# A decoder layer on one core: bias on VectorE, exp between the tanhs, x split two blocks ahead, maxima rows in two transfers

## What was changed

The bias of the output projection is added to the residual by VectorE instead of GpSimd, behind the first four value rows. The transposes and the join of the query and key weights stand between the groups of cross-attention keys, with their loads ahead; x is split two blocks ahead of its use. On ScalarE the first exp of the tile before stands between the two tanhs. VectorE makes the low part of the first cross-attention queries ahead of the first maximum. The rows of maxima are laid out so that two transfers carry them instead of four, they stand two chunks behind their last chunk instead of four, 46 chunks stand ahead of the first exp instead of 40, and the last four projections of later queries stand behind the rows.

```diff
--- before.py
+++ after.py
@@ -132,7 +132,7 @@
         ctx.enter_context(nc.psum_tensor("scores_kept", [P, T], F32))
         pj = [ctx.enter_context(nc.psum_tensor(f"pj{i}", [P, BLK], F32)) for i in range(4)]
 
-        loaded = {n: sem(f"loaded_{n}") for n in ("x0", "x1", "ctx0", "ctx1", "ctx2", "ctx3", "wqk", "wvo", "wco",
+        loaded = {n: sem(f"loaded_{n}") for n in ("x0", "x1", "ctx0", "ctx1", "ctx2", "ctx3", "wqk", "wvo", "wco", "b_o",
                                                   "b", "mask", "mask_rows", "xn", "ctx_rows")}
         ready = sem("product_ready")
         taken_by_dve = sem("product_taken_by_dve")
@@ -146,14 +146,19 @@
         parts_out = sem("parts_out")
         ones_set = sem("ones_set")
         dve_step = sem("dve_step")
+        x_biased = sem("x_biased")
         B_K3_MADE, MASK_MADE = 2, 7
 
         keys = [(a, min(BLK, S2P - a)) for a in range(0, S2P, BLK)]
 
-        groups = [("ck", h, a, n) for a, n in keys for h in range(KD)]
-        CK = len(groups)
-        groups += [("turn_q", 0, 0, BLK), ("turn_k", 0, 0, BLK), ("turn_v", 0, 0, BLK)]
+        ck_groups = [("ck", h, a, n) for a, n in keys for h in range(KD)]
+        CK = len(ck_groups)
+        groups = ck_groups[0:4]
+        groups += [("turn_q", 0, 0, BLK), ("turn_k", 0, 0, BLK)]
+        groups += ck_groups[4:6]
         groups += [("join_qk", 0, 0, BLK), ("vectors", 0, 0, BLK)]
+        groups += ck_groups[6:]
+        groups += [("turn_v", 0, 0, BLK)]
         groups += [("q", h, 0, BLK) for h in range(KD)]
         groups += [("join_vo", 0, 0, BLK), ("bias_vo", 0, 0, D)]
         groups += [("q", h, a * BLK, BLK) for a in range(1, NB) for h in range(KD)]
@@ -180,23 +185,24 @@
             sp.dma_start(w["ck"][:, :, :], s.w_ck).then_inc(loaded["ctx0"], 16)
             for a, n in keys:
                 sp.dma_start(ctxT[:, :, a:min(a + n, S2)], s.ctxT[:, :, a:min(a + n, S2)]).then_inc(loaded[f"ctx{a // BLK}"], 16)
+                if a == BLK:
+                    for name, weight in (("q", s.w_q), ("k", s.w_k)):
+                        sp.dma_start(w[name][:, :, :], weight).then_inc(loaded["wqk"], 16)
                 if a == 0:
                     sp.dma_start(mask_i[:, 0:S2], s.mask.partition_broadcast(P)).then_inc(loaded["mask"], 16)
                     sp.dma_start(mask_i[:, S2:S2P], s.mask[S2 - 1:S2].partition_broadcast(P)).then_inc(loaded["mask"], 16)
                     for name in ("ck", "q", "k", "v"):
                         sp.dma_start(b_col[name][:, :], s.b[name]).then_inc(loaded["b"], 16)
             sp.dma_start(ctxT[:, :, S2:S2P], s.ctxT[:, :, S2 - 1:S2], allow_slow_non_contiguous=True).then_inc(loaded["ctx3"], 16)
-            for name, weight in (("q", s.w_q), ("k", s.w_k)):
-                sp.dma_start(w[name][:, :, :], weight).then_inc(loaded["wqk"], 16)
             for a in range(2):
                 cols = slice(a * 2 * BLK, (a + 1) * 2 * BLK)
                 sp.dma_start(xT[:, :, cols], s.xT[:, :, cols]).then_inc(loaded[f"x{a}"], 16)
                 if a == 0:
                     sp.dma_start(w["v"][:, :, :], s.w_v).then_inc(loaded["wvo"], 16)
                     sp.dma_start(s.w_out[:, :, :], s.w_o).then_inc(loaded["wvo"], 16)
-            sp.dma_start(brow_o[:, :], s.b["o"].partition_broadcast(P)).then_inc(loaded["wvo"], 16)
-            sp.dma_start(s.b_co_row[:, :], s.b["co"].partition_broadcast(P)).then_inc(loaded["wvo"], 16)
-            sp.dma_start(b_col["cv"][:, :], s.b["cv"].rearrange("(k p) -> p k", p=P), allow_slow_non_contiguous=True).then_inc(loaded["wvo"], 16)
+            sp.dma_start(brow_o[:, :], s.b["o"].partition_broadcast(P)).then_inc(loaded["b_o"], 16)
+            sp.dma_start(s.b_co_row[:, :], s.b["co"].partition_broadcast(P)).then_inc(loaded["b_o"], 16)
+            sp.dma_start(b_col["cv"][:, :], s.b["cv"].rearrange("(k p) -> p k", p=P), allow_slow_non_contiguous=True).then_inc(loaded["b_o"], 16)
             sp.wait_ge(ones_set, 2)
             full = (NKT - 1) * P
             sp.dma_start(mask_rows[0:NKT - 1, :], s.mask[0:full].rearrange("(r n) -> r n", n=P)).then_inc(loaded["mask_rows"], 16)
@@ -225,11 +231,11 @@
             pool.memset(mask_part[:, 2:4, :].bitcast(F32), 1.0).then_inc(ones_set, 1)
             identity(nc, pool, s.ident, s.consts, 0)
 
-        def add_bias(pool):
-            pool.wait_ge(loaded["xn"], 16)
-            taken_up_to(pool, at["bias_vo", 0, 0, D])
-            pool.tensor_tensor(s.act[:, :, :], s.act[:, :, :],
-                               brow_o[:, :].unsqueeze(1).broadcast_to([P, NT, D]), ALU.add)
+        def add_bias(dve):
+            dve.wait_ge(loaded["xn"], 16)
+            taken_up_to(dve, at["bias_vo", 0, 0, D])
+            dve.tensor_tensor(s.act[:, :, :], s.act[:, :, :],
+                              brow_o[:, :].unsqueeze(1).broadcast_to([P, NT, D]), ALU.add).then_inc(x_biased, 1)
 
         s.add_bias = add_bias
 
@@ -242,7 +248,7 @@
             for n, (kind, i, a, cols) in enumerate(groups[0:V_ROWS]):
                 for need in {"ck": (f"ctx{a // BLK}",), "turn_q": ("wqk",), "turn_v": ("wvo",)}.get(kind, ()):
                     if need not in seen:
-                        pe.wait_ge(loaded[need], {"ctx0": 32, "ctx3": 32, "wqk": 32, "wvo": 80}.get(need, 16))
+                        pe.wait_ge(loaded[need], {"ctx0": 32, "ctx3": 32, "wqk": 32, "wvo": 32}.get(need, 16))
                         seen.add(need)
                 bank_free(pe, n)
                 bank = pj[n % 4]
@@ -308,6 +314,7 @@
                 n = at["bias_co", 0, 0, D]
                 bank_free(pe, n)
                 pe.wait_ge(loaded["wco"], 16)
+                pe.wait_ge(loaded["b_o"], 16 * 3)
                 for h in range(KD):
                     mm = pe.matmul(pj[n % 4][:, 0:D], b_col["cv"][:, h:h + 1].broadcast_to([P, P]), s.w_out[:, h, :],
                                    start=(h == 0), stop=(h == KD - 1))
@@ -336,6 +343,7 @@
 
         s.value_rows = value_rows_on_tensor, value_rows_on_scalar, value_rows_on_vector
         s.value_row_taken = value_row_taken
+        s.bias_added = lambda engine: engine.wait_ge(x_biased, 1)
         s.output_bias_made = lambda engine: taken_up_to(engine, at["bias_co", 0, 0, D])
         s.first_query_made = lambda engine: taken_up_to(engine, at["q", KD - 1, 0, BLK])
         s.query_made = lambda engine, t: taken_up_to(engine, at["q", KD - 1, t * P // BLK * BLK, BLK])
@@ -350,16 +358,18 @@
 
             for n, (kind, i, a, cols) in enumerate(groups[0:V_ROWS]):
                 if kind == "ck":
-                    act.wait_ge(ck_made, n + 1)
-                    act.copy(part[i][:, 0, a:a + cols].bitcast(F32R), ck[:, n % 2, 0:cols]).then_inc(ck_high, 1)
+                    nth = earlier(n, ("ck",))
+                    act.wait_ge(ck_made, nth + 1)
+                    act.copy(part[i][:, 0, a:a + cols].bitcast(F32R), ck[:, nth % 2, 0:cols]).then_inc(ck_high, 1)
                     continue
                 if kind in ("vectors", "bias_vo"):
                     continue
                 if kind == "q" and i == 0:
                     if a == 0:
                         x_block(0)
-                    if a + BLK < T:
-                        x_block(a // BLK + 1)
+                        x_block(1)
+                    if a + 2 * BLK < T:
+                        x_block(a // BLK + 2)
                 act.wait_ge(ready, n + 1)
                 if kind == "join_qk":
                     act.copy(w_qk[:, 0, :, :], pj[n % 4][:, :].rearrange("p (k d) -> p k d", k=KD)).then_inc(high_made, 1)
@@ -385,7 +395,7 @@
             assert link.done[0] == B_K3_MADE
 
             def low_of_key(n):
-                kind, i, a, cols = groups[n]
+                kind, i, a, cols = ck_groups[n]
                 dve.wait_ge(ck_high, n + 1)
                 dve.tensor_tensor(part[i][:, 1, a:a + cols].bitcast(F32R), ck[:, n % 2, 0:cols], part[i][:, 0, a:a + cols],
                                   ALU.subtract).then_inc(ck_low, 1)
@@ -398,17 +408,20 @@
             for n, (kind, i, a, cols) in enumerate(groups[0:V_ROWS]):
                 bank = pj[n % 4]
                 if kind == "ck":
-                    if n >= 2:
-                        low_of_key(n - 2)
-                        dve.wait_ge(ck_low, n - 1)
+                    nth = earlier(n, ("ck",))
+                    if nth >= 2:
+                        low_of_key(nth - 2)
+                        dve.wait_ge(ck_low, nth - 1)
                     dve.wait_ge(ready, n + 1)
-                    dve.scalar_tensor_tensor(out=ck[:, n % 2, 0:cols], in0=bank[:, 0:cols], scalar=b_col["ck"][:, i:i + 1],
+                    dve.scalar_tensor_tensor(out=ck[:, nth % 2, 0:cols], in0=bank[:, 0:cols], scalar=b_col["ck"][:, i:i + 1],
                                              in1=keep_key[:, a:a + cols], op0=ALU.add, op1=ALU.mult).then_inc(ck_made, 1)
-                    dve.wait_ge(ck_made, n + 1)
```

(76 more changed lines are left out.)

## What the kernel has to compute

```python
# self-attention, x is 2048 x 256
q = x @ Wq.T + bq;  k = x @ Wk.T + bk;  v = x @ Wv.T + bv
qk = q @ k.T
theta = 0.5 + 0.2 * sigmoid(qk) + 0.15 * tanh(qk) + 0.1 * relu(qk)
x = layernorm(x + softmax(theta) @ v @ Wo.T + bo)
# cross-attention, 16 heads of 16
scores = where(mask == 0, -1e9, qh @ kh.T / 4)
x = layernorm(x + (softmax(scores) @ vh) @ W_o.T + b_o)
# then experts with gelu(g) * u, a shared expert, and a last layernorm
```

## Where the time went without the edit

| what | before |
|---|---|
| time, median of 3 runs | 1362.68 us (1361.68 to 1364.41) |
| the profiled execution: own time / span | 1362.21 us / 1360.2 us |
| mean granted TensorE clock | 0.966 |
| PE busy | 1264.6 us (93%) |
| DVE (VectorE) busy | 1034.1 us (76%) |
| ACT (ScalarE) busy | 869.8 us (64%) |
| POOL (GpSimd) busy | 289.9 us (21%) |
| 20 to 78 us: PE busy, granted clock | 47.10 of 58 us, 0.85 |
| 78 to 335 us (self-attention): PE busy, granted clock | 237.46 of 257 us, 0.97 |
| 365 to 375 us (start of cross-attention): PE busy, granted clock | 10.00 of 10 us, 0.50 |
| one chunk: maximum on DVE / two matmuls on PE | 0.99 us / 0.38 us |
| one of the query projections in cross-attention, PE | 1.06 us |
| DVE idle before the first tanh sum | 4.00 us |
| 12 matmuls of 512 columns in self-attention | 2.75 us |

### Its profile

The page is one execution under the profiler, slowest core; times in us unless marked ns, Lnnn a source line. Parts: engine busy times, 40 slices in busy tenths (PEclk is TensorE's granted clock), DMA queues, the critical chain, the costliest instruction groups (busy, mean ns, idle before and its releaser), DMA issues.

```text
span 1360.2 us, 25825 instructions
## 1 busy us (share of the span) xinstructions
PE 1264.6 (93%) x9870; PEld 839.5 (62%) x9870; DVE 1034.1 (76%) x1696; ACT 869.8 (64%) x1665; POOL 289.9 (21%) x431
## 2 busy tenths in 40 slices
PE   7899989989899999999999999997898999999990
PEld 4688868875344444444444444444356999999990
DVE  4487757775789999999999999635744888888873
ACT  2376655652478888888888888763124766677650
POOL 0324424342200200000000000013243233333323
PEclk9899999998789999999999999999999999999995
DMA  8540002007214310000000000104013666666634
GB/s 292 145 54 1 1 1 56 1 6 98 94 22 63 49 19 2 2 2 2 2 2 2 1 2 1 48 16 144 1 33 139 211 213 207 197 202 200 212 86 131
DMA packets 40721, 100.71 MB, mean 74 GB/s; under 512 B 7736, under 2 KB 23924, under 8 KB 34356
## 3 DMA queue, kind: packets, MB, share of 16 engines
q1 hardware_dynamic: 33964, 88.10, 21.6%
q0 software_dynamic: 6144, 8.65, 3.6%
q10 hardware_dynamic: 520, 2.67, 1.6%
HBM read 81.03 MB, written 18.12 MB: 73 GB/s over the span
## 4 chain that ended last, share of the span: by engine, by line
PE 84%; DVE 6%; ACT 5%; DMA 2%; issue 1%; POOL 1%; SPq 0%; DVEq 0%; ACTq 0%; POOLq 0%
PE o_ps L1233 17%; PE gu_ps L89 13%; PE e_ps L1248 10%; PE a_ps L1171 10%; PE d_ps L89 7%; PE scores L89 6%; PE y L89 4%; PE gu_ps L1809 3%; PE turned L659 2%; PE pj L89 2%; PE d_ps L1818 1%; PE e_ps L1145 1%; ACT xprobs L1322 1%; ACT probs L754 1%; PE pj L251 1%
## 5 line engine op out<-in xcount | busy, mean ns | idle before, releaser
L1334 DVE TENSOR_REDUCE chunk_max<-a_ps 128x2 f32<-128x800 f32 (+1 forms) x512 | 481.6, 988 | 64.1 <-PE a_ps L1171 57.8
L1322 ACT ACTIVATE xprobs<-e_ps 128x512 f32<-128x512 f32 (+1 forms) x832 | 451.4, 596 | 107.2 <-PE e_ps L1248 102.2
L1233 PE MATMUL o_ps<-xprobs,cv 128*32 128x256 f32 (+1 forms) x3328 | 270.0, 397 | 4.7 <-ACT xout_sb L1310 4.0
L1171 PE MATMUL a_ps<-k_stack,q_stack 50*128 50x400 f32 (+1 forms) x768 | 157.6, 397 | 0.0
L1248 PE MATMUL e_ps<-q_stack,k_stack 52*128 52x512 f32 (+1 forms) x624 | 144.4, 445 | 0.5 <-DMA q_stack<-max_rows 0.5
L1233 PEld LDWEIGHTS o_ps<-xprobs,cv 128*32 128x32 f32 (+1 forms) x3328 | 66.0, 108 | 123.2 <-issue 68.6
L1171 PEld LDWEIGHTS a_ps<-k_stack,q_stack 50*128 50x128 f32 x768 | 73.2, 184 | 80.2 <-issue 33.8
L89 PE MATMUL gu_ps<-xgT,w_parts_gate 128*128 128x256 f32 x768 | 113.8, 284 | 4.6 <-DVE e_product L2041 3.6
L89 PE MATMUL gu_ps<-xgT,w_parts_up 128*128 128x256 f32 x768 | 114.0, 285 | 0.0
L1111 POOL CAST max_part<-neg_max 128x16 fp32r<-128x16 f32 x16 | 3.1, 197 | 496.6 <-DVE neg_max L1342 496.6
L1248 PEld LDWEIGHTS e_ps<-q_stack,k_stack 52*128 52x128 f32 (+1 forms) x624 | 69.2, 180 | 58.6 <-ACT xprobs L1322 44.2
(11 more groups left out here) (262 smaller groups left out, 1825.3 us busy)
## 6 DMA issues: line engine op xcount, KB each, us to landing
w_raw_gate<-in_wg SPq DMA_DIRECT2D x16, 1024.0 KB, 5.2
w_raw_up<-in_wu SPq DMA_DIRECT2D x16, 1024.0 KB, 4.8
w_raw_down<-in_wd SPq DMA_DIRECT2D x16, 1024.0 KB, 4.9
q_stack<-q_parts SPq DMA_DIRECT2D x18, 256.0 KB, 9.8
k_parts<-cv SPq DMA_DIRECT2D x2, 1602.0 KB
q_parts<-q_part SPq DMA_DIRECT2D x6, 512.0 KB, 3.4
k_stack<-k_parts SPq DMA_DIRECT2D x6, 400.5 KB
k_stack<-k_parts ACTq DMA_DIRECT2D x6, 400.5 KB
```

The lines of the kernel that those rows point to most:

```text
L1171: mm = pe.matmul(a_ps[place["chunk", c] % 2][:, BLK * ab:BLK * ab + b - a], queries(s, n, p)[rows, qt * P:(qt + 1) * P], s.k_stack[p // 4] ...
L1233: mm = pe.matmul(o_ps[VW * h:VW * (h + 1), at], s.cv[0:rows, j, G * g + h, :], probs[0:rows, (it * STEPS + j) % 2, h, at], start=(j == 0 a ...
L1322: act.activation(probs[0:rows, (it * STEPS + j) % 2, h, :], e_ps[at % 3][0:rows, :], ACT.Exp).then_inc(exp_done, 1)
L1334: dve.tensor_reduce(chunk_max[:, it % 2, 2 * pair:2 * pair + 2, qt, quarter], a_ps[at % 2][:, :].rearrange("p (a n) -> p a n", a=2)[:, :, ...
```

## Timing with the edit

The edit saved 2.4% of the run time.

| what | before | after |
|---|---|---|
| time, median of 4 runs | 1363.09 us (1361.68 to 1364.41) | 1330.78 us (1327.52 to 1334.15) |
| the profiled execution: own time / span | 1362.21 / 1360.2 us | 1334.15 / 1332.2 us |
| mean granted TensorE clock | 0.966 | 0.969 |

The ratio of the times is 0.9761, with a 95% interval of 0.9737 to 0.9785: 32 us less. The profiled execution after is the slowest of its four; two of the others had spans of 1325.5 and 1326.2 us at a clock of 0.974 and 0.975. So the two traces are only 28.0 us apart, and the other 4.3 us of the medians' 32.3 are in no trace of these two kernels.

The account below looks back on a forecast made before the run. The prediction took TensorE to bound the kernel where the change acts, and counted its idle time. Its terms, -9 - 1 + 0.5 - 10 - 4 + 3 = -20.5 us, gave 1342 us, range 1329 to 1354.

Parts of the forecast that it names:

- the projections: Ahead of self-attention: TensorE's wait and slow matmuls behind GpSimd's bias and VectorE's last low half of x go, about 9 us.
- self-attention: Second place of TensorE idle time: 10 us from the exp swap and 4 us from the earlier low half of first queries.
- The 1 us for the weights: In the projections: moving the query and key weights between the key groups may give 1 us.
- The price of the bias on VectorE: Bias estimated at 4.5 us on VectorE, mostly inside 4.0 us idle before the first tanh sum: 0.5 us back.
- The exp between the tanhs: Self-attention: turning probabilities waited 12.3 us in 12 tiles for the exp behind the full tanh; the swap gives 10 us.
- The low part of the first queries: Self-attention: making it earlier on VectorE ends TensorE waits of 4.2 us; taken as 4 us gained.
- The start of cross-attention: Twelve chunks behind the maxima rows: TensorE idle about 8 us instead of 5, 3 us lost; half clock behind it stays.

## Review

### Why the prediction was right, and where it was too small

The forecast was 20.5 us less, 1342 us; measured were 32.3 us less, 1330.8 us, near the lower edge of the stated range of 1329 to 1354. In the two traces, 28.0 us apart, the projections gave what was forecast (9.5 us), self-attention 17.4 instead of 14, and the start and the steps of cross-attention 3.6 where a loss of 3 was forecast; the untouched rest took 2.5 longer.

**The main cause.** The kernel is bound by TensorE, and it became faster because TensorE no longer waits for three pieces of work that stood in an unlucky order or on the wrong engine, and because less of its work falls under half clock. With ScalarE's exp between the tanhs alone, the kernel took 1347.6 us instead of 1361.6 (14.0 us); with the bias on VectorE alone 1351.2 us (10.4 us); with the low part of the first queries earlier alone 1356.2 us (5.5 us); with the new start of cross-attention alone 1359.4 us (2.2 us, its interval reaching no difference). They add up to 32.1 us, and the whole change measured 32.3, but that close agreement is luck: by the measured ratios, which are not quotients of these medians, and their intervals the four give 35.5 us, give or take 8, against 32.6. The split of x two blocks ahead and the new order of the key groups were not tried alone; the traces show 0.5 and 0.1 us for them.

**The projections: right.** The prediction said that GpSimd's long bias instruction held up VectorE's last low half of x, and with it TensorE, for 9 us with the slow matmuls behind the wait, and 1 us more for the order of the key groups. The first scores came 9.5 us earlier. With the bias moved alone, the held instruction fell from 7.32 to 1.22 us, and the stretch from the end of the bias products to the first scores from 20.6 to 11.8 us (11.3 with the whole change). The timeline before shows the manner: the GpSimd instruction ran from 39.02 to 48.79 us, and VectorE's, which began at 42.54, ended at 49.86, 1.07 us after it, as if it had not run at all until then (alone it takes 1.22). The Trainium skill, "SBUF — State Buffer", section "SBUF: two separate sides", states this as a rule: a GpSimd instruction that reads SBUF and a VectorE instruction with two SBUF inputs share a pair of ports by an exclusive lock, which the one that starts first keeps for its whole instruction. The trace agrees, with the 1.07 us above. The 1 us for the weights did not come: TensorE's first query products start at 29.63 us instead of 29.75.

**The price of the bias on VectorE: too high.** Predicted was 0.5 us on the path. With the bias moved alone, the stretch from the third scores to the first turning of probabilities took 7.56 us against 7.55 before: nothing. The instruction ran 4.41 us where VectorE had idled 4.00.

**The exp between the tanhs: mechanism right, size too small.** Predicted were 10 us, from a row of 12 waits for the exp, about 1 us each. With the swap alone, self-attention from its first scores to its last took 217.2 us instead of 229.6, 12.4 less, and an ordinary tile 13.1 instead of 14.1. Of the twelve waits nine were ordinary, two were of 1.9 us, where ScalarE's copy of the first queries also stood ahead of the exp, and one, at the end of self-attention, stayed. The eleven that went were worth 13.1 us from turning to turning. What the prediction left out is the clock: in the kernel before, TensorE ran at half clock for 3.4 us behind each of the two stands for VectorE's low part of the first queries, and with the swap alone those stands were still there (2.1 us each) but the half clock was not, 3.1 us more. It left out a loss, too: in tile 1 the exp waits for its shift (the amount subtracted ahead of it; 0.89 us idle on ScalarE), and the full tanh and four value rows now stand behind it. The first turning came 2.1 us later for that, and at half clock, 3.6 us in all up to the fifth scores. With the exp of that tile put back alone, the 2.1 us were gone (7.56 us instead of 9.68) and the turning took 1.09 us instead of 1.97. The rest of the 14.0 us that the swap alone gave lies outside self-attention: the half clock at the start of cross-attention ended sooner in that execution, 17.7 us behind the first exp scores instead of 24.2.

**The low part of the first queries: mechanism right, mis-sized.** Predicted were 4 us, from a row of the waits (TensorE's matmul on VectorE, 4.2 us in two). The row is right about the stands: TensorE stood 2.12 us each time. But each stand was followed by 3.4 us at half clock, in which 24 products took 4.36 us instead of 2.83, and this the prediction put at nothing. With this edit alone self-attention took 6.6 us less. Self-attention as a whole was forecast at 14 us less and gave 17.4 (21.0 from the fifth scores on). The two edits do not simply add: over the three steps with these tiles the swap alone saved 7.3 us, the earlier low part alone 6.7, and the whole change 11.9, since either one alone already removes the half clock there.

**The start of cross-attention: the step that failed.** The prediction took the time up to the first exp scores as 3 us of new idle time and the half clock behind it as unchanged. In the whole change the first exp scores came 5.2 us later, seen from the last scores of self-attention (337.9 - 261.2 against 359.6 - 288.1), but TensorE stood only 1.7 us more in that time (10.3 us against 8.6); the rest is six more chunks done ahead and slower matmuls. And the first output copy lost nothing (116.4 us behind the last scores against 116.2), because the half clock did not stay. It now begins while VectorE's maxima set TensorE's pace, where it costs little (a pair of chunk matmuls takes 0.70 instead of 0.45 us from about 332.5 us on), and ends at 349.4 us, 12 us behind the first exp scores; before, it ran from 356.4 to 383.8 us, 24 us of it in TensorE-bound work. After that, the fifteen steps from output copy to output copy are 0.25 us shorter each, 3.8 us in all, because six more chunks are done ahead: with those six taken back the steps are 34.26 us again, the start is 4 us shorter, and the time (1332.6 us) is not told from that of the whole change. So this part gives 3 to 4 us in the traces where the prediction has a loss of 3.

**What stays open.** Why the half clock ended after 12 us (14 with six chunks fewer ahead) in the four traces with the new order of the start, and after 24 us in the kernel before, was not settled. TensorE was busy all through those 24 us, so no idle time kept it there. It is not the new order alone: of the four traces with the old order three have 24 us, but the one with the swap on ScalarE alone has 17.7. That all twelve chunks are needed is excluded (with six of them it ended after 14). The projections behind the rows and the rows two chunks earlier were not tried apart. Each kernel has one trace, and the clock differs between executions of the same kernel: 19 of the kernel before lay from 1356.2 us (mean clock 0.971) to 1365.4 us (0.962).

### What to carry to other kernels

Where the chain of waits leaves the bounding engine once in every round, look at what stands ahead of the releasing instruction on its own engine: a swap of two ScalarE instructions was worth 1 us in each tile. But check the first round, where the instruction moved ahead may itself have to wait. Size a stand by the engine's own idle time, and then look at the granted clock behind it: here stands of 2.1 us cost 3.8 us each. The time for which the chain of waits is away from an engine (3.5 us here) is not its idle time. A long instruction on GpSimd is not free because GpSimd is idle: ask which VectorE instruction overlaps it.

### What the runs showed that was not expected

TensorE kept the half clock for 24 us without a pause in its work: 24.00 of 24.00 us busy at a granted clock of 0.51. This is the stretch of the kernel before (columns: us, then busy us and instructions of PE, PEld, DVE, ACT and POOL, then the clock, DMA share and GB/s):

```profile
360.00:384.00 24.00, 24.00 (x138) 9.53 (x138) 15.16 (x16) 13.02 (x24) 0.00 (x0) 0.51 0.09 33
```

In the kernel after, the same state lasted to 349.4 us, with 10.00 of 10 us busy from 340 to 350 us at 0.53. It had begun at 332.4 us, in a stretch in which TensorE was held by VectorE again and again for 0.2 to 0.9 us, with no longer stand in the eight us before:

```profile
332.05 0.46 PE L1194 MATMUL a_ps<-k_stack,q_first 50*128 50x400 f32 x2 [0.45 <-DVE chunk_max L1362]
...
332.94 0.70 PE L1194 MATMUL a_ps<-k_stack,q_first 50*128 50x402 f32 x2 [0.44 <-DVE chunk_max L1362]
```

And a saving can be counted twice. The two stretches of half clock at 189.2 and 209.7 us of the kernel before lie behind stands of 2.1 us. They are gone with the exp between the tanhs alone, though these stands are still there, and they are gone with the low part made earlier alone, though the waits of 1.9 us for the exp are still there. So experiments with one edit each give the price of a stand together with that of the clock, and their sum is more than the whole wherever two edits share one stretch of half clock.
